# Eigenvectors by a twisted factorisation: pivots by a recurrence of quotients, or by a recurrence of scaled minors

### What is the reference?

```python
L_norm = d_inv_sqrt[:, None] * L * d_inv_sqrt[None, :]
_, U = jnp.linalg.eigh(L_norm)
agg = jnp.einsum('mn,bnd->bmd', U.T, features)
h = jax.nn.relu(agg @ W1 + b1)
out = h @ W2 + b2
return jnp.einsum('nm,bmd->bnd', U, out)
```

### Which lines change?

The pivots are no longer formed one from another by a reciprocal. Instead the leading minors of both ends are carried: with `c` the diagonal less the eigenvalue and `w` the negated square of the element beside it, `Z[r+2] = c * Z[r+1] + w * Z[r]`. Both directions lie side by side in one operation of 128 x 2 x 4. The minors are held for 16 rows at a time, in two buffers; at the end of a segment they are scaled by a power of two, taken from the exponents of rows 14 and 15. While the next segment runs, four operations over 16 or 17 rows form the pivots `Q` and their reciprocals `R2` of the last one as quotients of neighbouring minors. The backward direction is stored in the order in which it is computed, and read with a reversed index behind the loop.

```diff
-        Qp = sb('Qp', [P, 512, 4])
-        Qm = sb('Qm', [P, 512, 4])
-        Rp = sb('Rp', [P, 512, 4])
-        Rm = sb('Rm', [P, 512, 4])
+        Q = sb('Q', [P, 512, 2, 4])
+        R2 = sb('R2', [P, 512, 2, 4])
+        Z = sb('Z', [P, 2, 18, 2, 4])
...
-                v.memset(Rp[:], 0.0)
...
-                for i in range(511):
-                    b = 511-i
-                    if i:
-                        v.wait_ge(fwd, 3*i)
-                    v.reciprocal(Rp[:, i, :], Qp[:, i, :]).then_inc(fwd, 1)
-                    if i:
-                        v.wait_ge(bwd, 3*i)
-                    v.reciprocal(Rm[:, b, :], Qm[:, b, :]).then_inc(bwd, 1)
-                    v.wait_ge(fwd, 3*i+1)
-                    v.scalar_tensor_tensor(out=Qp[:, i+1, :], in0=Rp[:, i, :], scalar=ME2[:, i:i+1],
-                            in1=Ct[:, i+1, :], op0=ALU.mult, op1=ALU.add).then_inc(fwd, 1)
-                    v.wait_ge(bwd, 3*i+1)
-                    v.scalar_tensor_tensor(out=Qm[:, b-1, :], in0=Rm[:, b, :], scalar=ME2[:, b-1:b],
-                            in1=Ct[:, b-1, :], op0=ALU.mult, op1=ALU.add).then_inc(bwd, 1)
-                    v.wait_ge(fwd, 3*i+2)
-                    v.tensor_scalar(Qp[:, i+1, :], Qp[:, i+1, :], TINY, None, ALU.add).then_inc(fwd, 1)
-                    v.wait_ge(bwd, 3*i+2)
-                    v.tensor_scalar(Qm[:, b-1, :], Qm[:, b-1, :], TINY, None, ALU.add).then_inc(bwd, 1)
...
+                def product(i):
+                    k, r = i//16, i%16
+                    w = both(ME2, i-1 if i else 0, 511-i if i else 510)
+                    w = w.broadcast_to([P, 2]) if w.shape[1]==1 else w
+                    v.tensor_tensor(mm_[:, i%2], Z[:, k%2, r], w.unsqueeze(2).broadcast_to([P, 2, 4]),
+                            ALU.mult).then_inc(cross, 1)
+                def finished(k, part):
+                    X = Z[:, k%2].rearrange('p r d g -> p r (d g)')
+                    rows = slice(16*k, 16*k+16)
+                    if part==0:
+                        v.tensor_scalar(gd_[:], X[:, 1:18, :], TINY, None, ALU.add).then_inc(guard, 1)
+                    elif part==1:
+                        v.wait_ge(guard, k+1)
+                        v.reciprocal(rec[:], gd_[:]).then_inc(recs, 1)
+                    elif part==2:
+                        v.wait_ge(recs, k+1)
+                        v.tensor_tensor(R2[:, rows].rearrange('p k d g -> p k (d g)'), gd_[:, 0:16, :], rec[:, 1:17, :],
+                                ALU.mult).then_inc(pivots, 1)
+                    else:
+                        v.tensor_tensor(Q[:, rows].rearrange('p k d g -> p k (d g)'), gd_[:, 1:17, :], rec[:, 0:16, :],
+                                ALU.mult).then_inc(pivots, 1)
...
+                for k in range(32):
+                    X = Z[:, k%2]
+                    flatX = X.rearrange('p r d g -> p (r d g)')
+                    for r in range(16):
+                        i = 16*k+r
+                        v.wait_ge(minor, i+k+1)
+                        v.tensor_tensor(tt[:], both(Ct, i, 511-i), X[:, r+1], ALU.mult).then_inc(term, 1)
+                        if r<15:
+                            product(i+1)
+                        if r==14:
+                            v.tensor_scalar(MG[:], flatX[:, 112:128].bitcast(I32), EXPONENT, None,
+                                    ALU.bitwise_and).then_inc(expo, 1)
+                        if r==15:
+                            v.wait_ge(expo, k+1)
+                            v.scalar_tensor_tensor(out=MX[:], in0=MG[:, 0:8].bitcast(F32), scalar=SMALLEST,
+                                    in1=MG[:, 8:16].bitcast(F32), op0=ALU.max, op1=ALU.max).then_inc(big, 1)
+                        v.wait_ge(term, i+1)
+                        v.tensor_tensor(X[:, r+2], tt[:], mm_[:, i%2], ALU.add).then_inc(minor, 1)
+                        if k and r in (1, 4, 7, 10):
+                            finished(k-1, (r-1)//3)
+                    if k<31:
+                        v.wait_ge(big, k+1)
+                        v.tensor_scalar(SC[:].bitcast(I32), MX[:].bitcast(I32), EXPONENT, None,
+                                ALU.bitwise_xor).then_inc(scale, 1)
+                        v.wait_ge(scale, k+1)
+                        v.wait_ge(minor, 17*(k+1))
+                        v.tensor_tensor(Z[:, (k+1)%2, 0:2].rearrange('p r d g -> p r (d g)'),
+                                X[:, 16:18].rearrange('p r d g -> p r (d g)'), SC[:].unsqueeze(1).broadcast_to([P, 2, 8]),
+                                ALU.mult).then_inc(minor, 1)
+                        v.wait_ge(minor, 17*(k+1)+1)
+                        product(16*(k+1))
...
-                L(v.tensor_tensor(G1, Qp[:], Qm[:], ALU.add))
+                L(v.tensor_tensor(G1, Q[:, :, 0, :], Q[:, ::-1, 1, :], ALU.add))
...
-                    v.tensor_tensor(CF[:, g, 1:512], Rm[:, 1:512, g:g+1].rearrange("p a b -> p (a b)"), E[:, 0:511],
+                    v.tensor_tensor(CF[:, g, 1:512], R2[:, 510::-1, 1, g], E[:, 0:511],
```

More of the change, by code:

```diff
@@ L1752, in eigvecs @@
         PS = PhaseSemaphores(nc, ctx)
-        sb = lambda n, s: ctx.enter_context(nc.sbuf_tensor('vv_'+n, s, F32))
+        sb = lambda n, s, d=F32: ctx.enter_context(nc.sbuf_tensor('vv_'+n, s, d))
         sem = lambda n: PS('vv_'+n)
         Ct = flat(T['whhT'][:]).rearrange('p (k g) -> p k g', g=4)
-        Qp = sb('Qp', [P, 512, 4])
-        Qm = sb('Qm', [P, 512, 4])
-        Rp = sb('Rp', [P, 512, 4])
-        Rm = sb('Rm', [P, 512, 4])
+        Q = sb('Q', [P, 512, 2, 4])
+        R2 = sb('R2', [P, 512, 2, 4])
+        Z = sb('Z', [P, 2, 18, 2, 4])
+        tt = sb('tt', [P, 2, 4])
+        mm_ = sb('mm', [P, 2, 2, 4])
+        MG = sb('MG', [P, 16], I32)
+        MX = sb('MX', [P, 8])
+        SC = sb('SC', [P, 8])
         G1 = flat(T['wihT'][:]).rearrange('p (k g) -> p k g', g=4)
+        gd_, rec = [flat(T['wihT'][:])[:, 136*q:136*q+136].rearrange('p (r c) -> p r c', c=8) for q in range(2)]
         gm = sb('gm', [P, 4])
@@ L1763, in eigvecs @@
         CB = V
-        zero = sb('zero', [P, 512])
+        zero = sb('zero', [P, 1])
         re4 = lambda t:t.rearrange('p k g -> p (k g)').rearrange('p (g k) -> p g k', g=4)
-        ZF = re4(Qp[:])
-        ZB = re4(Qm[:])
+        halves = Q[:].rearrange('p k d g -> p (k d g)').rearrange('p (h k) -> p h k', h=2)
+        ZF = halves[:, 0, :].rearrange('p (g k) -> p g k', g=4)
+        ZB = halves[:, 1, :].rearrange('p (g k) -> p g k', g=4)
         CUM = re4(G1)
@@ L1794, in eigvecs @@
         lm = sem('lm')
-        fwd = sem('fwd')
-        bwd = sem('bwd')
+        cross = sem('cross')
+        term = sem('term')
+        minor = sem('minor')
+        expo = sem('expo')
+        big = sem('big')
+        scale = sem('scale')
+        guard = sem('guard')
+        recs = sem('recs')
+        pivots = sem('pivots')
         lmd = sem('lmd')
@@ L2055, in _ @@
                 v.memset(zero[:], 0.0)
-                v.memset(Rp[:], 0.0)
                 L(v.tensor_tensor(Ct, D[:].unsqueeze(2).broadcast_to([P, 512, 4]),
                         LAM[:].unsqueeze(1).broadcast_to([P, 512, 4]), ALU.subtract))
-                v.tensor_scalar(Qp[:, 0, :], Ct[:, 0, :], TINY, None, ALU.add)
-                L(v.tensor_scalar(Qm[:, 511, :], Ct[:, 511, :], TINY, None, ALU.add))
                 v.wait_ge(bt['diag'], 1)
                 v.tensor_reduce(gc[:], gd[:], AX.X, ALU.add).then_inc(bt['gc'], 1)
-                for i in range(511):
-                    b = 511-i
-                    if i:
-                        v.wait_ge(fwd, 3*i)
-                    v.reciprocal(Rp[:, i, :], Qp[:, i, :]).then_inc(fwd, 1)
-                    if i:
-                        v.wait_ge(bwd, 3*i)
-                    v.reciprocal(Rm[:, b, :], Qm[:, b, :]).then_inc(bwd, 1)
-                    v.wait_ge(fwd, 3*i+1)
-                    v.scalar_tensor_tensor(out=Qp[:, i+1, :], in0=Rp[:, i, :], scalar=ME2[:, i:i+1],
-                            in1=Ct[:, i+1, :], op0=ALU.mult, op1=ALU.add).then_inc(fwd, 1)
-                    v.wait_ge(bwd, 3*i+1)
-                    v.scalar_tensor_tensor(out=Qm[:, b-1, :], in0=Rm[:, b, :], scalar=ME2[:, b-1:b],
-                            in1=Ct[:, b-1, :], op0=ALU.mult, op1=ALU.add).then_inc(bwd, 1)
-                    v.wait_ge(fwd, 3*i+2)
-                    v.tensor_scalar(Qp[:, i+1, :], Qp[:, i+1, :], TINY, None, ALU.add).then_inc(fwd, 1)
-                    v.wait_ge(bwd, 3*i+2)
-                    v.tensor_scalar(Qm[:, b-1, :], Qm[:, b-1, :], TINY, None, ALU.add).then_inc(bwd, 1)
@@ L2083, in _, with both @@
-                v.wait_ge(fwd, 3*511)
-                v.wait_ge(bwd, 3*511)
-                L(v.tensor_tensor(G1, Qp[:], Qm[:], ALU.add))
+                def both(t, a, b):
+                    if a==b:
+                        return t[:, a:a+1]
+                    if a<b:
+                        return t[:, a:b+1:b-a]
```

(20 more changed lines are left out.)

### What does the profiler show before the change?

The page is one execution under the profiler, slowest core; times in us unless marked ns, Lnnn a source line. Parts: engine busy times, 40 slices in busy tenths (PEclk is TensorE's granted clock), DMA queues, the critical chain, the costliest instruction groups (busy, mean ns, idle before and its releaser), DMA issues. The chain is left out here.

```text
span 4445.4 us, 79264 instructions
## 1 busy us (share of the span) xinstructions
PE 3284.1 (74%) x22490; PEld 2441.6 (55%) x22490; DVE 3459.4 (78%) x22975; ACT 1769.1 (40%) x6970; POOL 102.3 (2%) x185
## 2 busy tenths in 40 slices
PE   5787787777777777766665878877677008999998
PEld 5677676676666666666563544544335004555554
DVE  8898898898889888877778888888899993333332
ACT  2333343333333333343343555555475001444443
POOL 0000000000000000000000000000010000010010
PEclk5555555555555555555555988998899558999999
DMA  3000000000000000000000000000000000000000
GB/s 99 2 2 2 2 2 2 2 2 2 2 1 1 1 1 1 1 1 1 1 1 1 1 1 1 1 1 1 1 1 1 1 0 19 5 5 5 10 5 10
DMA packets 15184, 22.26 MB, mean 5 GB/s; under 512 B 622, under 2 KB 10395, under 8 KB 14235
## 3 DMA queue, kind: packets, MB, share of 16 engines
q1 hardware_dynamic: 14746, 17.20, 1.3%
HBM read 10.90 MB, written 6.29 MB: 4 GB/s over the span
## 5 line engine op out<-in xcount | busy, mean ns | idle before, releaser
L1228 PE MATMUL hh_redc<-hh_rc,g_ones 128*128 128x1 f32 x1020 | 298.9, 362 | 387.2 <-DVE hh_rc L884 387.2
L1198 PEld LDWEIGHTS hh_yps<-hh_XR,g_ag 128*128 128x128 bf16 x11469 | 510.9, 116 | 2.0 <-DVE g_ag L1083 2.0
L1228 PEld LDWEIGHTS hh_redc<-hh_rc,g_ones 128*128 128x128 f32 x1020 | 255.3, 311 | 455.4 <-DVE hh_rc L884 455.4
L1149 ACT ACTIVATE hh_ry<-hh_z,g_ident 128x1 f32<-128x1 f32 x510 | 150.2, 295 | 868.1 <-DVE hh_z L875 850.0
L1198 PE MATMUL hh_yps<-hh_XR,g_ag 128*128 128x3 bf16 x11469 | 417.7, 167 | 1.9 <-DVE g_ag L1083 1.9
L1231 PE MATMUL hh_upd<-hh_ry,g_ones 128*128 128x2 f32 x1020 | 284.6, 349 | 120.5 <-DVE hh_ry L896 110.4
L1231 PEld LDWEIGHTS hh_upd<-hh_ry,g_ones 128*128 128x128 f32 x1020 | 255.6, 311 | 149.0 <-issue 148.3
L616 PE MATMUL p_gate<-p_hs,g_wihT 128*128 128x256 f32 (+2 forms) x624 | 319.5, 619 | 16.2 <-DVE p_hh L473 9.1
L1194 PE MATMUL hh_redb<-hh_red,g_ones 128*128 128x2 f32 x1022 | 285.1, 349 | 59.2 <-ACT hh_sqa L1135 42.8
L1653 DVE TENSOR_TENSOR g_YT<-ew_C,ew_PR 128x56 f32<-128x56 f32 x1280 | 276.9, 216 | 41.7
L532 ACT ACTIVATE p_ga<-p_gate,g_bl 128x256 f32<-128x256 f32 (+2 forms) x312 | 175.7, 565 | 332.9 <-PE p_gate L618 227.7
(11 more groups left out here) (473 smaller groups left out, 8181.7 us busy)
## 6 DMA issues: line engine op xcount, KB each, us to landing
out_dram<-p_ob SPq DMA_DIRECT2D x16, 256.0 KB, 2.3
g_V<-in_adj_dram SPq DMA_DIRECT2D x1, 1024.0 KB, 5.2
lstm_weights<-g_wihT SPq DMA_DIRECT2D x1, 1024.0 KB, 4.0
lstm_weights<-g_whhT SPq DMA_DIRECT2D x1, 1024.0 KB, 6.0
g_wihT<-lstm_weights SPq DMA_DIRECT2D x1, 1024.0 KB, 4.8
g_whhT<-lstm_weights SPq DMA_DIRECT2D x1, 1024.0 KB, 6.9
g_w<-in_L_gnn_W_dram SPq DMA_DIRECT2D x1, 512.0 KB
su_w<-in_L_gnn_W_dram SPq DMA_DIRECT2D x2, 128.0 KB
```

Source lines behind the costliest of these rows:

```text
L1198: mm = t.matmul(yps[:, 3*mb:3*mb+3], Ab[:, k, nb, mb*P:(mb+1)*P], XH[:, nb, 1::2], start=(nb==kb and k==0), stop=(nb==3 and k==2))
L1228: t.matmul(redc[:, j:j+1], ones[:], rc[:], start=True, stop=True).then_inc(S['redc'], 1)
```

### How long did it take before?

| | |
|---|---|
| median of 3 runs | 4447.5 us (4443.95 to 4450.15) |
| profiled execution, its own time | 4447.06 us |
| its span in the trace | 4445.4 us |
| VectorE (DVE) busy | 3459.4 us, 78% of the span |
| TensorE (PE) busy | 3284.1 us, 74% |
| ScalarE (ACT) busy | 1769.1 us, 40% |
| mean granted TensorE clock | 0.677 of full speed |

### What was expected?

The prediction took VectorE's serial recurrence in the eigenvector stage as the bound: steps 215 us, segment ends 9, block operations 10, small terms 3 less 2, given as 237 against 352 us, 115 us less; forecast 4333 us, between 4310 and 4372.

### Did it help?

The edit saved 2.2% of the run time.

| | before | after |
|---|---|---|
| median | 4445.73 us (4 runs, 4443.56 to 4450.15) | 4348.8 us (4 runs, 4345.14 to 4351.62) |
| ratio to before | | 0.978, 95% interval 0.9763 to 0.9797 |
| profiled execution, its span | 4445.4 us | 4343.4 us |
| VectorE busy | 3459.4 us | 3342.9 us |
| mean granted TensorE clock | 0.677 | 0.681 |

The kernel is 97 us faster by the medians and 102 us by the two traces. Nearly all of it is in the recurrence. Before, it ran from 3238.40 us, the first reciprocal, to 3588.13 us, where the first operation behind the loop starts: 349.7 us. After, it runs from 3236.56 to 3485.85 us, 249.3 us, with the pivots of the last segment in it.

What follows compares the result with a forecast made beforehand.

Steps and rivals of the forecast that it cites:

- VectorE alone is on the path: In the eigenvector stage VectorE runs the serial recurrence alone, TensorE and ScalarE idle, so its savings come off the end.
- A step of 0.42 us, 215 us in all: In the recurrence, two dependent eight-element operations at 0.21 us each, third product not waited for; 512 steps.
- Ends of segments, 9 us: In the recurrence, rescaling 31 segments adds one more dependent operation each, about 0.3 us.
- Block operations, 10 us: In the recurrence, 128 operations of 128 or 136 elements, 0.15 us each at 1.1 ns an element, half hidden.
- Small terms: Last segment's pivots and wider-stride reads behind the loop cost some 3 us; dropping the old pivots' memset saves 2 us.
- The case for a slower kernel: Recurrence operations at 0.25 us don't overlap: 512 steps 384 us, block operations 40 us more; slower by over 0.2%: chance 0.03.

### Why was the prediction right in the main and 16 us off?

The kernel took 4348.8 us where 4333 us were forecast. **The main cause of the measured gain** is the shorter chain of dependent operations in a step of the recurrence: three before, 0.684 us a row, two after, 0.40 us in a plain row. Two runs show it. With the kernel before cut to one of its two directions, so with half of the operations and the same chain, a step still took 0.676 us, against 0.684. With the kernel before and only the guard's addition taken out, two dependent operations instead of three, the kernel took 4347.2 us, the same as the whole change (4348.8 us).

The balance of the recurrence, 349.7 us before and 249.3 us after, follows from that. Going from three operations to two is worth 0.20 us a row, about 104 us. The new pair, a product and a sum of 0.166 us each, is shorter than the pair of reciprocal (0.178 us) and multiply-add (0.217 us): 0.48 to 0.40 us a row, another 41 us. This second part is there only because both directions share one operation: with the new kernel's two directions written as separate operations a plain step took 0.49 us, and the kernel 4407.5 us, 59 us more. The block operations and the ends of the segments take back some 44 us, of which 24.5 us are the wide reciprocals. So the new form of the recurrence by itself, beyond dropping the third operation, came out even.

The steps of the prediction:

- **VectorE alone is on the path.** Held: TensorE and ScalarE were idle from 3426 us on in both traces, and the recurrence ended at 3588 us before and at 3486 us after; the 102 us by which the span fell are the 102 us by which the stage fell (from the stage's first operation to the first one behind the loop it was 356.3 us before and 253.9 us after).
- **A step of 0.42 us, 215 us in all.** The mechanism held: two dependent operations, the other product hidden. The size was 10 us too large; it measured 0.40 us, 205 us. Dependent products and sums of eight elements follow each other as fast as those of four, 0.20 us. (The older recurrence's 0.51 us, given as from sum to sum, stands in its rows from product to product; the period is the same.)
- **Ends of segments, 9 us**, for the rescaling of the minors every 16 rows, taken as one more dependent operation. They measured 12 us, 0.39 us each: the rescaling starts 0.28 us behind the last sum instead of 0.20, as its factor is ready later, and the next segment's first step has its second product ahead of the product with the diagonal, 0.09 us.
- **Block operations, 10 us. This step failed.** These are the four operations a segment, over 128 or 136 elements, that form the pivots and their reciprocals. The forecast gave every one the per-element time of a plain product, 1.1 ns, and counted half of it as hidden. That is right for the products (0.08 us added to their steps) and far off for the reciprocal, which takes 995 ns for 136 elements and adds 0.79 us to its step. The block operations cost about 30 us, 24.5 of them in the reciprocal. With that one replaced by a multiplication by one, of the same shape, the kernel took 4323.9 us, 24.9 us less.
- **Small terms.** The last segment's pivots cost 1.8 us; the reads with a wider stride cost next to nothing (1064 and 1072 ns an operation against 1049 and 1032), and the memset of the old pivots that went saved some 2 us, as forecast.
- **The case for a slower kernel**, in which a step's three operations don't overlap at all and the kernel ends near 4530 us, did not come: the second product starts 0.08 us behind the first.

Together 249 us where 237 were forecast: 20 us too little for the block operations and 3 for the segments' ends, 10 too much for the steps and 1 for the small terms. That the forecast came within 16 us is in part luck, as the 10 us too much for the steps hid nearly half of the 23 us that were missing. The rest of the 16 us between 4333 and 4348.8 us, some 3 us, is within the spread of the runs (4345.1 to 4351.6 us), and no cause is shown for it.

The Trainium skill, "VectorE: DVE Perf Modes", section "First, the fixed hardware budget", says that the reciprocal runs as an iterated division on the chained ALU slices, with a repeat count of 8, where an addition needs one slice. The traces fit this: from 4 to 136 elements it grew from 178 to 995 ns, 6.2 ns an element, where the product from 8 to 128 elements grew from 166 to 285 ns, 1.0 ns an element.

The same page of the Trainium skill, section "The TRN2 errata — SBUF-src ops pay a fixed extra latency per instruction", gives a float32 addition of two tensors of N elements (N + 151) cycles at 0.96 GHz, compared there with measurements at 512 and 2,048 elements. By this formula an estimate is 166 ns for eight elements and 161 ns for four. The traces agree: the median of the sum of eight elements is 166 ns, and with the directions apart that of four elements is 155 ns. So eight elements cost little more than four, and the two directions could be put into one operation for next to nothing.

### What carries over to other kernels?

In a serial recurrence of tiny operations count the dependent operations in a step: each costs its own duration plus some 0.04 us here, as long as what else runs fits into the gaps, and taking one out is the gain to look for first, before the arithmetic is recast. Then count the operations that start between two dependent ones at their issue interval (0.08 us here), since a wait that has become short is soon overtaken by them: in the old loop leaving a whole direction out made a step only 0.01 us shorter, so the directions' being apart cost next to nothing there, while beside the short chain merging them was worth 58 us. Work that is batched and moved into the gaps must be priced by its own kind of operation: the batched reciprocal cost six times as much an element as a product, and stood on the chain that it was meant to leave.

### What did the runs show of the hardware?

- The reciprocal on VectorE is cheap when small and dear when wide: 178 ns for 4 elements a partition, 995 ns for 136, where a multiplication by a constant of 136 took 224 ns.
- Independent small operations started every 0.07 to 0.08 us though each lasts 0.16 us, and dependent ones 0.20 us apart; a 128 x 128 product of 0.28 us put between two dependent operations delayed the second by only 0.08 us.
- Taking half of the operations out of the old loop made a step 0.01 us shorter, 0.676 against 0.684 us on average.
